# Counting the steps past the threshold on ScalarE with summed signs, in a spiking layer with attention behind it

## The chip, the cores and the metric

One core of one Trainium2 chip runs the whole kernel. The metric is the device time of one execution in microseconds (us). Before the change it is 286.62 us, the median of 3 runs (286.34 to 286.76).

## What is computed

x has the shape (2, 2048, 512), cond (2, 512). The first layer is a chain over the 2048 time steps, for each batch and each of the 512 features by itself:

```python
rates = jax.nn.relu(inputs) * DT            # DT = 0.001
def step(voltage, rate_t):
    spikes = voltage
    for _ in range(4):
        voltage = voltage + rate_t
        spikes = jnp.floor(voltage)
        voltage = voltage - spikes
    return (voltage, spikes)
# scan over time from initial_state; x = x + all_spikes / DT
```

The second layer adds an attention on x with 16 heads whose query is one vector per batch and head, so that the same output row is added to every time step of a batch; its weights are Wq, Wk, Wv, Wt and Wo, and a mask whose rows are all equal blanks keys.

## The kernel before

**Units.** The 2 x 2048 x 512 values are worked on feature-major in 32 units: batch b, a chunk c of 512 time steps (four chunks per batch), and a group g of 128 features (four groups). Unit u is (b * 4 + c) * 4 + g; two units are a pair h. A rate is so small that a voltage passes 1 at most once in a chunk. So a unit is done with one scan over 1024 values (each rate twice, added twice: the voltage after each second substep), and then with finding the one time step in which the voltage passes 1: `count` (L726) counts the places of the path at or past 1; a table `left` that holds 512, 511, ... 0 is compared with that count, and the equal place is the step. `voltage_before` (L746) picks the voltage before it into vprev, `rate_at` (L753) its rate into rstar, `mark_step` (L737) writes a one-hot row, `rates_after` (L760, called by late) keeps the rates behind it. For the pair together, eight small instructions on 128x2 (`first_add`, `wrap`, `next_add`, L773 to L789) go through the four substeps of that one time step; `spike_height` (L796) and `add_spikes` (L832) add the spike to xT. `start_bits`, `start_top` and `start_low` (L805 to L822) put the voltage left over into the unit's rates, so that `carry` on ScalarE (L536) can sum them with its accumulator: that sum, vend, is the start voltage of the same features in the next chunk. Chunk 3 of a batch carries nothing (pairs 6, 7, 14 and 15).

**VectorE's order** is written by hand in half(h), which runs for h = 0 to 15: the two scans of pair h, its counts and what hangs on them, the small instructions and spikes of pair h - 1 in between, `between(h)` with one piece of the attention's middle at some h (mid_q(0) at 9, mid_scores(0) at 11, mid_max(0) at 12, mid_share(0) at 13, mid_comb(0) at 14, mid_o(0) at 15), and the first small instructions of pair h. scan_path(u) waits for vend of unit u - 4, that is for carry(h - 2).

**ScalarE's order** is also a list: pair_evict(h) (L520, L527) writes from PSUM the doubled rates of a unit into a ring of 8 slots and its x into xT; carry(h); weight_evict for the transposed weights; `A_evict` and `back_evict` (L546, L550, L506), which belong to a chunk's way back to time-major; square_masks (L612), a test that the mask's rows are equal; and the middle of the attention (mid_y_rows to mid_row).

**TensorE** transposes x into the banks pin (pair_in(h)), and for each finished chunk back(b, c) makes the product with U (pAP), transposes the chunk back to time-major (pbk), and adds into pY. mid_y, mid_w, mid_exp, mid_sum, mid_tot, mid_z, pe_row_parts and row_sum are the middle of a batch's attention. keep_busy issues filler matmuls in batch 1's middle only.

**GpSimd** writes the start voltage of a unit in front of its path (unit_start, L468), compares the mask's rows (compare_masks, L482, once per chunk of batch 0) and makes all of batch 0's and half of batch 1's last additions of the output row (add_rows, L454). SyncE issues the loads in order; load_x(1, c) waits for the square of mask slice c.

Behind the last pair VectorE runs mid_q(1), then a list of linked instructions, each waiting for the one before, that test that the shortcuts hold (goods, good, goodall, L974 to L988), then mid_scores(1). If a test fails, a general path behind the launch's main part computes all of it another way; TensorE brings goodall together (L1197) ahead of mid_exp(1).

## Time and profile before

| | |
|---|---|
| median of 3 runs | 286.62 us (286.34 to 286.76) |
| profiled execution, its own time | 285.71 us |
| its span, first to last instruction | 284.0 us |
| busy, TensorE matmul | 152.3 us (54%) |
| busy, VectorE | 241.8 us (85%) |
| busy, ScalarE | 143.4 us (50%) |
| busy, GpSimd | 79.5 us (28%) |
| mean granted TensorE clock | 0.742 of full |

All times in the profile are from the start of the span of that one execution. PE is TensorE, PEld its weight loads, DVE VectorE, ACT ScalarE, POOL GpSimd, SP SyncE. Instructions on one engine overlap a little at their ends, so the distance between two starts says more than a duration. The time in brackets behind a row is the engine's idle time before it, and what ended it.

### The profile page before, as it was taken

What the parts mean: (1) busy time and instruction counts of PE and PEld (TensorE: products, weight loads), DVE (VectorE), ACT (ScalarE), POOL (GpSimd) and SP (SyncE); (2) the same over time, 40 slices, a digit from 0 to 9 for tenths busy, and PEclk for the clock granted to TensorE, in tenths of its full rate; (3) what the DMA queues carried; (4) which work ended last, traced back from release to release, by engine and by line L of the source; (5) the groups of instructions that cost most, each with busy time, mean ns of one, the idle gap of its engine ahead of it and who ended that gap; (6) DMA issues with size and microseconds to landing.
All of it is one profiled execution on the core that took longest, in us unless ns stands there. A gap on an engine that the chain in (4) does not pass through costs nothing.

```text
span 284.0 us, 3540 instructions
## 1 busy us (share of the span) xinstructions
PE 152.3 (54%) x1131; PEld 102.9 (36%) x1131; DVE 241.8 (85%) x538; ACT 143.4 (50%) x215; POOL 79.5 (28%) x88
## 2 busy tenths in 40 slices
PE   3698698472375206720748202872446778998000
PEld 2487597342352104410422101631324544545000
DVE  1999989999999999999999999999999932610970
ACT  4725968848881949470461726891953342122000
POOL 5070000700070127701000000010124059920980
PEclk9999955666757557555886855799595899999755
DMA  6999921600300040040000000000000003650581
GB/s 166 383 408 405 372 90 62 235 2 0 121 28 0 0 148 3 1 136 12 0 2 0 1 0 0 3 0 1 0 2 0 0 3 148 258 187 2 213 318 67
DMA packets 13703, 26.82 MB, mean 94 GB/s; under 512 B 616, under 2 KB 2800, under 8 KB 13168
## 3 DMA queue, kind: packets, MB, share of 16 engines
q1 hardware_dynamic: 13680, 26.55, 25.7%
q8 instruction: 10, 0.16, 0.2%
q14 instruction: 13, 0.11, 0.1%
HBM read 18.16 MB, written 8.39 MB: 93 GB/s over the span
## 4 chain that ended last, share of the span: by engine, by line
DVE 39%; issue 30%; POOL 11%; ACT 7%; PE 5%; DMA 3%; SPq 1%; DVEq 1%; POOLq 1%; ACTq 0%
DVE arena L720 14%; POOL xn L454 11%; DVE arena L760 5%; DVE arena L753 4%; DVE xT L832 3%; ACT arena L536 3%; DVE vpre L789 3%; DMA xT<-in_L_cond_Wt_dram 3%; PE pM L1149 2%; DVE arena L726 2%; DVE arena L737 2%; PE pbk L209 2%; ACT arena L520 1%; DVE arena L746 1%; DVE nvlt L783 1%
## 5 line engine op out<-in xcount | busy, mean ns | idle before, releaser
L536 ACT ACTIVATE arena<-arena 128x2056 uint8<-128x2056 f32 x24 | 46.0, 1917 | 36.6 <-DVE arena L822 35.4
L720 DVE TENSOR_TENSOR_SCAN arena<-arena,vend 128x1024 f32<-128x1024 f32 x24 | 60.3, 2526 | 1.2 <-ACT arena L536 1.1
L468 POOL COPY arena<-vend 128x1 f32<-128x1 f32 x24 | 9.7, 406 | 141.7 <-ACT arena L536 141.7
L209 PE MATMUL pbk<-ident,xT 128*128 128x128 f32 x192 | 38.9, 361 | 12.6 <-ACT woT L506 6.5
L520 ACT ACTIVATE arena<-pin 128x1024 f32<-128x1024 f32 x32 | 33.1, 1033 | 16.3 <-PE pin L209 16.3
L454 POOL TENSOR_TENSOR xn<-xn,arena 128x512 f32<-128x512 f32 x24 | 33.2, 1421 | 22.4 <-ACT arena L606 22.4
L209 PEld LDWEIGHTS pbk<-ident,xT 128*128 128x128 f32 x192 | 30.4, 187 | 19.6 <-ACT woT L506 6.7
L209 PE MATMUL pin<-ident,xn 128*128 128x128 f32 x128 | 29.1, 394 | 13.0 <-ACT xT L527 11.3
L209 PEld LDWEIGHTS pin<-ident,xn 128*128 128x128 f32 x128 | 23.0, 209 | 23.6 <-issue 18.7
L220 PE MATMUL pAP<-xT,U 128*32 128x128 f32 x256 | 13.9, 387 | 23.1 <-DVE xT L832 23.0
L746 DVE SCALAR_TENSOR_TENSOR arena<-arena,cnt 128x513 f32<-128x513 f16 x32 | 24.1, 754 | 0.2
L753 DVE SCALAR_TENSOR_TENSOR arena<-arena,cnt 128x512 f32<-128x512 f16 x32 | 23.9, 747 | 0.0
L832 DVE SCALAR_TENSOR_TENSOR xT<-arena,spk,xT 128x512 f32<-128x512 bf16 x32 | 22.6, 749 | 0.6
L720 DVE TENSOR_TENSOR_SCAN arena<-arena,vinit 128x1024 f32<-128x1024 f32 x8 | 18.6, 2344 | 4.4 <-ACT arena L520 4.4
L726 DVE TENSOR_SCALAR_CACHE_REDUCE arena<-arena 128x512 f32<-128x512 f32 x32 | 21.7, 680 | 0.0
L506 ACT COPY xn<-pbk 128x512 f32<-128x512 f32 x32 | 17.8, 591 | 3.8 <-PE pbk L209 3.6
L220 PEld LDWEIGHTS pAP<-xT,U 128*32 128x32 f32 x256 | 10.1, 155 | 26.5 <-DVE xT L832 25.0
L527 ACT COPY xT<-pin 128x512 f32<-128x512 f32 x32 | 19.1, 595 | 0.0
L783 DVE SCALAR_TENSOR_TENSOR nvlt<-vpre 128x2 f32<-128x2 f32 x64 | 18.4, 287 | 0.8
L482 POOL TENSOR_TENSOR xn<-xn,arena 128x2048 int32<-128x2048 int32 x4 | 18.5, 4633 | 1.0 <-DVE arena L903 1.0
L760 DVE SCALAR_TENSOR_TENSOR arena<-arena,cnt 128x512 f32<-128x512 f16 x24 | 17.8, 748 | 0.0
L1000 DVE TENSOR_TENSOR xn<-xn,arena 128x512 f32<-128x512 f32 x8 | 12.4, 1617 | 3.5 <-ACT arena L606 3.5
(129 smaller groups left out, 233.7 us busy)
## 6 DMA issues: line engine op xcount, KB each, us to landing
xn<-in_x_dram SPq DMA_DIRECT2D x7, 1024.0 KB, 7.8
xn<-in_mask_SxS_bk_dram SPq DMA_DIRECT2D x4, 1024.0 KB, 14.4
out_dram<-xn SPq DMA_DIRECT2D x4, 1024.0 KB, 4.3
out_dram<-xn SPq DMA_DIRECT2D x7, 512.0 KB, 2.8
xn<-in_x_dram SPq DMA_DIRECT2D x4, 256.0 KB, 3.9
xT<-in_L_cond_Wt_dram SPq DMA_DIRECT2D x1, 1024.0 KB, 7.9
xT<-in_L_cond_Wq_dram SPq DMA_DIRECT2D x1, 1024.0 KB, 12.1
wk_sb<-in_L_cond_Wk_dram SPq DMA_DIRECT2D x1, 1024.0 KB, 21.4
```

Of the source, the lines that this page charges most:

```text
L209: last = nc.tensor.transpose(dst[:, i * P:(i + 1) * P], s, ident[:, :])
L220: last = nc.tensor.matmul(pAP[slab(t), 0:P], U[:, g, b, :], xT[:, slot, g, t * P:(t + 1) * P], start=(g == 0), stop=(g == G - 1))
L454: nc.gpsimd.tensor_tensor(xn[:, b * NT + t, :], xn[:, b * NT + t, :], orow, ALU.add).then_inc(s_add, 1)
L520: nc.scalar.activation(rate_of(u).rearrange("p (n two) -> p n two", two=2), pin[u % 2][:, :].unsqueeze(2).to_broadcast([P, CHUNK, 2]), ACT ...
L536: nc.scalar.activation(spilt, rest_of(u).unsqueeze(2).to_broadcast([P, CHUNK + 2, SUB]), ACT.Copy, accum_out=vend[:, u // G, u % G:u % G + ...
L720: nc.vector.tensor_tensor_scan(path[:, u % 2, 2:PATH], rate_of(u), rate_of(u), begin, ALU.add, ALU.add).then_inc(s_path, 1)
L726: nc.vector.tensor_scalar(path[:, u % 2, 2:PATH:2], path[:, u % 2, 3:PATH:2], 1.0, None, ALU.is_ge, ALU.add, accum_out=steps_of(u)).then_i ...
L746: nc.vector.scalar_tensor_tensor(path[:, u % 2, 0:PATH:2], left[:, 0:CHUNK + 1], steps_of(u), path[:, u % 2, 1:PATH:2], ALU.is_equal, ALU. ...
L753: nc.vector.scalar_tensor_tensor(rate_of(u)[:, 1::2], left[:, 0:CHUNK], steps_of(u), rate_of(u)[:, 0::2], ALU.is_equal, ALU.mult, accum_ou ...
L760: nc.vector.scalar_tensor_tensor(rate_of(u)[:, 1::2], left[:, 0:CHUNK], steps_of(u), rate_of(u)[:, 0::2], ALU.is_lt, ALU.mult).then_inc(s_ ...
L783: nc.vector.scalar_tensor_tensor(nvlt[:, :], vpre[:, :], 1.0, vpre[:, :], ALU.is_ge, ALU.subtract).then_inc(s_chain, 1)
L832: nc.vector.scalar_tensor_tensor(xs, hot[:, u % G, 0:CHUNK], spk[:, u % G:u % G + 1], xs, ALU.mult, ALU.add).then_inc(s_x1T, 1)
```

## The change

- ScalarE does the count: an activation Sign over the 512 voltages of a unit with the bias -0.99999994 and the accumulator (sum of signs) into signs[:, u]. The table left holds 512, 510, ... -512 for it. VectorE's count goes.
- ScalarE's list: evictions come one pair ahead and are woven between the counts, as count, evict, count, evict (counts_and_evicts(h, h + 1)); squares, A_evict and back_evict of some chunks change their place against the carries.
- The ring of rates has 6 slots in place of 8. vprev, spk and the new left_off have a column for each unit, so that two waits on VectorE go.
- half(h) without the counts is woven anew: rate_at and mark_step of the second unit come ahead of spike_height and add_spikes.
- TensorE's list: pair_in comes one pair later against the rest, back(1, 1) comes ahead of pair_in(15) and mid_tot(0), back(1, 2) ahead of mid_z(0); back_A of chunk (1, 1) waits for s_f, the Exp in mid_part(0).
- The tests get a tighter bound for the rates and six more linked instructions: vprev below 1, and that a unit whose signs say "passed" is one whose voltage fell.

The core of the diff:

```diff
-    ARENA = 13230
-    RING = 8
+    ARENA = 11174
+    RING = 6
...
+    RATE_MAX = 0.249
+    BELOW_ONE = 0.999999940395355224609375
...
-                nc.gpsimd.iota(left_ii, pattern=[[-1, CHUNK + 2]], base=CHUNK, channel_multiplier=0).then_inc(s_iota, 1)
+                nc.gpsimd.iota(left_ii, pattern=[[-2, CHUNK + 2]], base=CHUNK, channel_multiplier=0).then_inc(s_iota, 1)
...
+                def counts_and_evicts(h, pair):
+                    for i in range(PAIR):
+                        count(PAIR * h + i)
+                        if pair < UNITS // PAIR:
+                            evict(PAIR * pair + i)
...
+                def count(u):
+
+                    act.wait_ge(s_path, u + 1)
+                    if u == 0:
+                        act.wait_ge(s_const, 3)
+                    nc.scalar.activation(path[:, u % 2, 2:PATH:2], path[:, u % 2, 3:PATH:2], ACT.Sign,
+                                         bias=below[:, :], accum_out=signs[:, u:u + 1]).then_inc(s_cnt, 1)
...
-                def count(u):
-
-                    dve.wait_ge(s_path, u + 1)
-                    nc.vector.tensor_scalar(path[:, u % 2, 2:PATH:2], path[:, u % 2, 3:PATH:2], 1.0, None, ALU.is_ge,
-                                            ALU.add, accum_out=steps_of(u)).then_inc(s_cnt, 1)
...
-                    count(u)
+                    voltage_before(u)
                     if h:
                         next_add(h - 1, 2)
-                    voltage_before(u)
+                    rate_at(u)
                     if h:
                         wrap(h - 1, 3)
-                    rate_at(u)
+                    mark_step(u)
                     if h:
                         start_bits(h - 1)
-                    mark_step(u)
+                    voltage_before(u + 1)
                     if h:
                         start_top(h - 1)
-                    count(u + 1)
+                    rate_at(u + 1)
                     if h:
                         start_low(h - 1)
-                    voltage_before(u + 1)
+                    mark_step(u + 1)
                     if h:
                         spike_height(h - 1)
                         add_spikes(u - 2)
                         add_spikes(u - 1)
-                    rate_at(u + 1)
-                    mark_step(u + 1)
                     between(h)
...
+                link(nc.vector.tensor_scalar(goods[:, 0:UNITS], vprev[:, :], 1.0, None, ALU.is_lt))
+                link(nc.vector.tensor_reduce(good[:, 4:5], goods[:, 0:UNITS], AX, ALU.min))
+                link(nc.vector.tensor_scalar(crossed[:, :], signs[:, :], float(-CHUNK), None, ALU.is_gt))
+                link(nc.vector.tensor_tensor(goods[:, 0:UNITS], vprev[:, :], left_off[:, :], ALU.add))
+                link(nc.vector.scalar_tensor_tensor(goods[:, 0:UNITS], goods[:, 0:UNITS], 0.0, crossed[:, :],
+                                                    ALU.is_gt, ALU.is_equal))
+                link(nc.vector.tensor_reduce(good[:, 5:6], goods[:, 0:UNITS], AX, ALU.min))
...
+                    if k == NC + 1:
+                        pe.wait_ge(s_f, 1)
```

ScalarE's list behind carry(2), as it now reads (the list before is in the functions printed above):

```diff
                 carry(2)
+                counts_and_evicts(4, 5)
                 weight_evict(woT, USE_WO)
-                square_masks(1)
                 carry(3)
-                pair_evict(7)
+                counts_and_evicts(5, 6)
                 A_evict(0, 1)
                 back_evict(0, 1)
                 carry(4)
-                pair_evict(8)
-                square_masks(2)
+                counts_and_evicts(6, 7)
+                square_masks(1)
                 carry(5)
-                pair_evict(9)
+                counts_and_evicts(7, 8)
                 A_evict(0, 2)
                 back_evict(0, 2)
-                pair_evict(10)
+                square_masks(2)
+                counts_and_evicts(8, 9)
                 square_masks(3)
-                pair_evict(11)
                 A_evict(0, 3)
                 back_evict(0, 3)
+                counts_and_evicts(9, 10)
```

**The order on ScalarE, from the Exp of mid_exp(0) back to the carry before it and on to the next carry.** L536 (L555) is a carry, L520 and L527 (L531 and L538) an eviction, L545 a count, L577 (L596) the Exp, L546, L550 and L506 (L565, L569, L512) the A and back evictions of chunk (1, 0). Before:

```order
L536 ACTIVATE arena,vend<-arena 128x2056 x2
L577 ACTIVATE arena,psum_rows<-arena,nmx 128x512
L580 COPY pT<-pY 128x512
L520 ACTIVATE arena<-pin 128x1024
L527 COPY xT<-pin 128x512
L520 ACTIVATE arena<-pin 128x1024
L527 COPY xT<-pin 128x512
L546 COPY A_rows<-pAP 128x128
L550 COPY A_sb<-pAP 128x128
L506 COPY xn<-pbk 128x512 x4
L536 ACTIVATE arena,vend<-arena 128x2056 x2
```

Now:

```order
L555 ACTIVATE arena,vend<-arena 128x2056 x2
L545 ACTIVATE arena,signs<-arena,below 128x512
L531 ACTIVATE arena<-pin 128x1024
L538 COPY xT<-pin 128x512
L545 ACTIVATE arena,signs<-arena,below 128x512
L531 ACTIVATE arena<-pin 128x1024
L538 COPY xT<-pin 128x512
L596 ACTIVATE arena,psum_rows<-arena,nmx 128x512
L599 COPY pT<-pY 128x512
L565 COPY A_rows<-pAP 128x128
L569 COPY A_sb<-pAP 128x128
L512 COPY xn<-pbk 128x512 x4
```

The Exp stood directly behind the carry; it now stands behind two counts, each of which waits for a scan, and behind two evictions.

**The order on TensorE around the share matmul of mid_tot(0)** (L1106, now L1125). L209 on pin is pair_in, L220 the product of a back, L227 its product into pY, L234, L241 and L1119 are mid_z(0). Before:

```order
L209 MATMUL pin<-ident,xn 128x128 x8
L1106 MATMUL pM<-share,same_all 128x1
L220 MATMUL pAP<-xT,U 32x128 x16
L209 MATMUL pbk<-ident,xT 128x128 x4
L1047 MATMUL pAP<-ident,A_rows 128x128
L209 MATMUL pbk<-ident,xT 128x128 x12
L227 MATMUL pY<-xn,A_sb 32x512 x4
L234 MATMUL pM<-comb,rows 128x32 x4
L241 MATMUL pM<-wvT,vec 32x128 x16
L1119 MATMUL pM<-ident,rows 128x128
```

Now:

```order
L214 MATMUL pin<-ident,xn 128x128 x8
L1125 MATMUL pM<-share,same_all 128x1
L225 MATMUL pAP<-xT,U 32x128 x16
L214 MATMUL pbk<-ident,xT 128x128 x4
L1066 MATMUL pAP<-ident,A_rows 128x128
L214 MATMUL pbk<-ident,xT 128x128 x12
L232 MATMUL pY<-xn,A_sb 32x512 x4
L239 MATMUL pM<-comb,rows 128x32 x4
L246 MATMUL pM<-wvT,vec 32x128 x16
L1138 MATMUL pM<-ident,rows 128x128
```

The rows are alike, but the back between the share and mid_z(0) was that of chunk (1, 1) and is now that of chunk (1, 2), since back(1, 1) has moved ahead of the pin transposes (pair 15) in the first row.

## Rows read from the trace of the kernel before

**Rows 1.** The page, parts 1 and 2: busy times; granted TensorE clock in 40 slices.
```profile
PE 152.3 (54%) x1131; PEld 102.9 (36%) x1131; DVE 241.8 (85%) x538; ACT 143.4 (50%) x215; POOL 79.5 (28%) x88
PEclk9999955666757557555886855799595899999755
```

**Rows 2.** The page, part 4: the chain that ended last, by engine.
```profile
DVE 39%; issue 30%; POOL 11%; ACT 7%; PE 5%; DMA 3%; SPq 1%; DVEq 1%; POOLq 1%; ACTq 0%
```

**Rows 3.** Timeline of VectorE, half 10: start us, us, engine, line, operation, tiles.
```profile
149.85 2.35 DVE L720 TENSOR_TENSOR_SCAN arena<-arena,vend 128x1024 f32<-128x1024 f32 x1
...
154.48 0.68 DVE L726 TENSOR_SCALAR_CACHE_REDUCE arena<-arena 128x512 f32<-128x512 f32 x1
...
155.20 0.76 DVE L746 SCALAR_TENSOR_TENSOR arena<-arena,cnt 128x513 f32<-128x513 f16 x1
...
162.67 2.35 DVE L720 TENSOR_TENSOR_SCAN arena<-arena,vend 128x1024 f32<-128x1024 f32 x1
```

**Rows 4.** Timeline of ScalarE in the same half, its carries and evictions.
```profile
157.83 1.92 ACT L536 ACTIVATE arena<-arena 128x2056 uint8<-128x2056 f32 x1 [5.59 <-DVE arena L822]
159.65 0.19 ACT L536 ACTIVATION_READ_ACCUMULATOR arena<-arena 128x1 f32 x1
...
161.85 1.00 ACT L520 ACTIVATE arena<-pin 128x1024 f32<-128x1024 f32 x1
...
163.22 1.03 ACT L520 ACTIVATE arena<-pin 128x1024 f32<-128x1024 f32 x1
```

**Rows 5.** Timeline of ScalarE, mid_exp(0).
```profile
175.39 0.72 ACT L577 ACTIVATE arena<-arena,nmx 128x512 f32<-128x512 f32 x1 [0.63 <-DVE nmx L917]
...
177.41 0.59 ACT L580 COPY pT<-pY 128x512 f32<-128x512 f32 x1 [1.21 <-PE pY L209]
```

**Rows 6.** Timeline of ScalarE: a square, and two sets of A_evict and back_evict.
```profile
32.63 2.02 ACT L612 ACTIVATE xn<-xn,ones 128x2048 f32<-128x2048 int32 x1
...
53.77 0.30 ACT L546 COPY A_rows<-pAP 128x128 f32<-128x128 f32 x1
...
57.45 0.59 ACT L506 COPY xn<-pbk 128x512 f32<-128x512 f32 x1 [0.27 <-PE pbk L209]
...
181.03 0.31 ACT L546 COPY A_rows<-pAP 128x128 f32<-128x128 f32 x1
...
185.13 1.92 ACT L536 ACTIVATE arena<-arena 128x2056 uint8<-128x2056 f32 x1 [0.54 <-DVE arena L822]
```

**Rows 7.** VectorE's scans (L720): ns min/median/max, and what they waited for.
```profile
L720 DVE TENSOR_TENSOR_SCAN arena<-arena,vend x24: 2339/2348/6636, 36.7 to 217.9; 128x1024 f32<-128x1024 f32 x24
...
  ACT arena L536: 1.1, 1
```

**Rows 8.** Timeline of TensorE: pY product, A products, batch 1's combine and turned row.
```profile
58.18 1.93 PE L227 MATMUL pY<-xn,A_sb 128*32 128x512 f32 x8 [0.77 <-ACT xn L506]
...
179.01 1.94 PE L220 MATMUL pAP<-xT,U 128*32 128x128 f32 x32
...
230.12 1.08 PE L220 MATMUL pAP<-xT,U 128*32 128x128 f32 x32
...
255.23 1.08 PE L234 MATMUL pM<-comb,rows 128*128 128x32 f32 x8
...
258.08 0.33 PE L1119 MATMUL pM<-ident,rows 128*128 128x128 f32 x1
```

**Rows 9.** Timeline of VectorE, half 15: its first scan and mid_o(0).
```profile
215.56 2.35 DVE L720 TENSOR_TENSOR_SCAN arena<-arena,vend 128x1024 f32<-128x1024 f32 x1
...
226.48 0.28 DVE L937 TENSOR_TENSOR qsel<-pM,headmask 128x128 f32<-128x128 f32 x1
```

**Rows 10.** Timeline of VectorE: a test, and the first instruction of mid_scores(1).
```profile
240.87 1.02 DVE L977 TENSOR_SCALAR goods<-rstar 128x32 f32<-128x32 f32 x1
...
246.53 0.74 DVE L914 COPY_PREDICATED arena<-arena,pS 128x512 f32<-128x512 uint8 x1 [1.80 <-PE pS L255]
```

**Rows 11.** Timeline of GpSimd: twelve of the sixteen additions of add_rows(0).
```profile
235.66 14.82 POOL L454 TENSOR_TENSOR xn<-xn,arena 128x512 f32<-128x512 f32 x12
```

119 lines of the change are left out of this document (60 added, 59 removed).

## The prediction

> **What bounds the kernel now.** I read the page's busy times first: VectorE is busy 85% of the span, ScalarE 50% [rows 1]. The chain that ended last gives VectorE 39% and most of its "issue" share too, since between two overlapping VectorE instructions the chain shows "issue" [rows 2]. So from about 10 to 230 us the kernel is one VectorE queue: sixteen calls of half(h), each handling one pair of units. I call S the start of the first scan of a half. Then I read one undisturbed half on VectorE: it takes 12.8 us from S to the next S, and in it a count costs 0.72 us from its start to the start of voltage_before behind it [rows 3]. Then ScalarE in the same half: it waits 5.6 us for start_low (L822), then runs the two carries, each 2.0 us from start to the accumulator's end, and then evicts a unit in 1.4 us [rows 4]. The reader is to see one thing in these two groups: ScalarE has room, but its room lies before start_low, and the next half's first scan needs the first carry's vend. Behind 230 us the chain is one long ping-pong through the second batch's middle to the last additions, and there every delay is paid in full.
>
> **What the change takes off VectorE.** Thirty-two counts go. A count costs 0.72; about 0.07 of it hid the small next_add or start_low behind it, which now stands alone. So 0.65 each, 1.3 per half, 16 x 1.3 = 20.8 us. A half without a wait lasts 11.5.
>
> **What it puts on ScalarE.** No row shows Sign; the nearest is Exp with a pointer bias and an accumulator on 128x512: 0.72, and 0.2 more for the accumulator read [rows 5]. The bounds are 0.6 (a plain copy of 512, [rows 6]) and 1.0 (Relu of 1024, [rows 4]); I take 0.8, free for the next instruction after 0.7. The order on ScalarE is now count(u), evict, count(u+1), evict. count(u) can start at S+2.4, when the first scan is written; voltage_before(u) stands at S+4.6, so it is hidden. The second scan is written at S+4.7; count(u+1) is done at 5.5, and VectorE wants it at 6.5: hidden, by 0.9. After the second evict ScalarE is free at S+6.8 (4.7 + 0.7 + 1.4). This is the step that decides: evictions that used to run straight behind the carries, while VectorE was still in its scans, are now held back behind the second scan. Whatever ScalarE has between there and the carries (call it X) must be over by 11.5 - 2.0 = S+9.5, or the next scan waits. So 2.7 us are free, and the rest of X is a wait on VectorE.
>
> **The waits, half by half.** A set of A_evict and back_evict took 4.2 us with TensorE at its lower clock level and 3.6 with it mostly at the upper one [rows 6]; four weight evictions alone are the 4.2 less its first 1.0, 3.2; at the upper level 2.7. A square is 2.0 [rows 6].
> Half 1: X is the wqT evictions and a square, 4.7: wait 2.0, of which 1.1 is there today [rows 7]; +0.9.
> Halves 2 and 4: X 3.2; +0.5 each, 1.0.
> Halves 3 and 5: X 4.2; +1.5 each, 3.0.
> Half 6: X 2.0, but the half is 1.0 shorter (no rates_after for chunk 3); +0.3.
> Halves 7 and 8 have no carry to serve; halves 10, 11 and 14 have X of 2 or less: 0.
> Half 9: A_evict(0,3) can't begin before half 8 has added its spikes (S8+9.6) and the A product ran (1.9); its set ends at S8+15.2, which is S9+3.9. count(18) is just in time. But evict(20) waits for pair_in(10), which TensorE now has behind back(0,3) with its pY product: the transposes end at S9+6.1, the evict at 7.5, count(19) at 8.3 where 6.5 was wanted: +1.9. Then mid_y_rows starts at 9.6, and the combine, heads and turn behind it take 0.6 + 3.2 [rows 8], so mid_q(0) waits until 13.5, where VectorE arrives at 11.6: +1.8. Together 3.7.
> Half 12: mid_exp(0) now stands behind counts 24 and 25 and both evictions (S+6.8). From the Exp's start to the end of the four transposes it takes 2.0 [rows 5], then back(1,0)'s A product 1.9 [rows 8], the set 3.5, the carry 2.0: 16.2 against 12.0 (mid_max is in this half); +4.2.
> Half 13: back(1,1) is now ahead of carry(12), and its A product waits for mid_part's Exp (the new wait on s_f, since pAP holds the column that Exp reads): 6.8 + 0.3 + 1.1 + 3.5 + 2.0 = 13.7 against 11.5; +2.2.
> Half 15: on TensorE back(1,2) is now ahead of mid_z(0), and on ScalarE A_evict(1,2) is behind count(31), free at S+5.4. The set 4.2, 0.2, the pY product 1.9, then combine, heads and the turned row 3.2 [rows 8]: s_ot at S+15.0. Today VectorE reaches mid_o(0) at S+10.9 without a wait [rows 9]; less 1.3 it is there at 9.6. +5.4, and the last pair's chain and spikes are queued behind it.
> Sum of waits: 0.9 + 1.0 + 3.0 + 0.3 + 3.7 + 4.2 + 2.2 + 5.4 = 20.7. Against 20.8 saved the scan phase ends where it ends today, about 230 us.
>
> **Edits that I cost at nothing.** The ring of six: evict(u) needs rate_at and the carry of unit u-6, three halves back, and that carry is ahead of it on ScalarE anyway; the two units less would cost only if a carry were over two halves late. Wider vprev, spk and left_off take away waits that were never last. The squares of slices 1 to 3 move up to two halves later and so do the loads of batch 1 on SyncE's queue behind them; they are wanted tens of us later, and would cost a wait at pair_in(10) only if they slipped by two more halves. compare_masks still stretches a VectorE instruction to 6.6 where 2.3 is normal [rows 7], as today; one comparison falls in each chunk of batch 0. The memset of below is 0.1 under a load.
>
> **The further guard.** Six linked instructions are added on VectorE between mid_q(1) and mid_scores(1). Today VectorE finishes there 1.8 us before the scores are in [rows 10]. The tensor_scalar on 128x32 took 1.02 though it is tiny: GpSimd is running its sixteen additions at 14.82/12 = 1.23 each at that time [rows 11], and each such tensor_scalar ends with one of them; the reductions between are not held. Of the six, two are tensor_scalars. The other two that aren't reductions have two SBUF inputs, as the scan has, which GpSimd's comparison stretched by 4.3 [rows 7]. So four are held, 4 x 1.23 = 4.9, less the 1.8: +3.1. The lower bound, if only the two tensor_scalars are held, is 2 x 1.23 + 2 x 0.2 for the others = 2.9, less 1.8: +1.1.
> The Trainium skill (SBUF — State Buffer, section "SBUF: two separate sides") says that GpSimd and VectorE take a shared port pair as an exclusive lock, VectorE for operations in a two-port mode or with two SBUF inputs, and that the loser blocks fully. By that rule all four are held and the term is the upper one; by the tensor_scalar rows alone it would be the lower one. The scan's row agrees with the rule.
>
> **Sum.** -20.8 + 20.7 + 3.1 = +3.0 us. The profiled execution took 285.71 (span 284.0), so 288.7 by it; it lies 0.9 under the median of 286.62, and against that median the forecast is 289.6. About 0.2%, 0.6 us, is what this kernel's measurement can tell from no change.
>
> **Rivals.**
> (a) TensorE is granted its upper level where I took the lower. Place: halves 3, 5, 9, 12 and 15. Price: the A product is 1.1 instead of 1.9, a set 3.5 instead of 4.2, the pY product 1.1 instead of 1.9 [rows 6, 8]: 0.7 + 0.7 + 0.9 + 1.4 + 1.5 = 5.2, ending at 284.4, faster than before. For it: the level is at or near full from 180 to 200 and after 220 [rows 1]. Against: it was at half wherever TensorE had waited some 4 us, and these sets now begin behind such waits. It decides from about 60% of the places. Chance 0.15.
> (b) The waits on ScalarE don't come, because counts and sets interleave better than I drew: then the scan phase ends 20 us earlier, about 269. Against it: every wait above is in the program order of one queue. Chance 0.05.
> (c) The guard costs its lower bound: 287.6. Chance 0.15.
> (d) TensorE idles some 3 us before the guard's verdict reaches it, since the matmul that reads goodall stands ahead of the 14 fillers; its clock falls and fillers, transposes and the z product run at half level: 2 to 4 us more, about 292.6. The Trainium skill (TensorE: Matmul & The Clock Gate, section "Part 1: The HAM clock gate") says that idleness brings the lower level back. Chance 0.1.
> The forecast itself has 0.55.
>
> **How the numbers follow.** The predicted time is the forecast's, 289.6. Steps of half a us in ten waits make it uncertain by 2 to 3 on either side. The range 283.0 to 293.5 takes in (a), (c), (d) and the bounds of the guard and of Sign; (b) and the tails are left out. Faster: (b), most of (a), a little of the forecast: 0.2. Within 0.2%: the edges of (a), (c) and the forecast: 0.08. Slower: 0.72.
>
> **What would show it.** VectorE's time a half should be 11.5 where nothing waits (10, 11). Its idle time before the scan should be put down to the carries on ScalarE, about 4 us in half 12 and 2 in half 13; idle before mid_o(0) about 5, before mid_q(0) about 2. ScalarE's idle time before the carries should be nearly gone in halves with a set. mid_scores(1) should start without idle time right behind goodall, some 3 us later against mid_q(1) than today. It is wrong if Sign takes over 1 us, if scans don't wait in halves 12 and 13, or if the new comparisons take 0.2 each.

## The result and the profile after

| | before | changed |
|---|---|---|
| median of the runs, us | 286.66 | 299.07 |
| lowest and highest, us | 286.34, 286.76 | 297.16, 301.71 |
| the profiled execution, us | 285.71 | 297.95 |
| its span, us | 284.0 | 296.2 |
| its mean granted TensorE clock | 0.742 | 0.688 |

One of the changed kernel's four executions (301.71), and one of guard_on_before's below, ran in a slower state; without them the medians are 297.95 and 287.89, and every difference between kernels below is taken from these two.

The change makes the kernel slower: the ratio is 1.041, with a 95% interval of 1.034 to 1.048. The forecast was 289.6, in a range that ended at 293.5. So the direction was right and the size was not: 3.0 us were forecast for the profiled execution and 12.2 came.

The page of the changed kernel: busy times, granted clock in 40 slices, and the chain that ended last by engine.

```profile
PE 157.0 (53%) x1131; PEld 106.6 (36%) x1131; DVE 226.4 (76%) x480; ACT 169.4 (57%) x279; POOL 78.6 (27%) x89
...
PEclk9985558657755555558675955899577599789855
...
DVE 25%; issue 22%; PE 20%; ACT 17%; POOL 11%; DMA 1%; POOLq 1%; DVEq 0%; SPq 0%; ACTq 0%
```

Against [rows 1, 2]: VectorE has 15 us less to do and ScalarE 26 more. In the chain VectorE's share falls from 39 to 25%, and TensorE's rises from 5 to 20. Part of that rise was forecast (the sets for which scans wait hold transposes of TensorE), and part was not; the rows further down show which products.

VectorE in half 10, where nothing waits (start us, us, engine, line, operation, tiles), to be held against [rows 3]:

```profile
149.48 2.35 DVE L741 TENSOR_TENSOR_SCAN arena<-arena,vend 128x1024 f32<-128x1024 f32 x1
...
154.12 0.75 DVE L759 SCALAR_TENSOR_TENSOR arena<-arena,signs 128x513 f32<-128x513 f16 x1
...
160.99 2.35 DVE L741 TENSOR_TENSOR_SCAN arena<-arena,vend 128x1024 f32<-128x1024 f32 x1
```

The half lasts 11.51 us, where it lasted 12.82: 1.3 less, as forecast. The counts on ScalarE (L545, ns minimum/median/maximum):

```profile
L545 ACT ACTIVATE arena<-arena,below x32: 753/768/805, 9.2 to 220.1; 128x512 f32<-128x512 f32 x32
L545 ACT ACTIVATION_READ_ACCUMULATOR arena<-arena,below x32: 184/187/210, 9.8 to 220.8; 128x1 f32 x32
```

0.77 us, where 0.8 was taken. Next, what VectorE (and ScalarE's counts) waited for, from the list of waits: us in total, times, longest us.

```profile
ACT arena L545 <- DVE arena L741: 31.2, 19, 6.8
...
DVE qsel L918 <- PE pM L1091: 15.8, 2, 12.3
DVE arena L741 <- ACT arena L555: 14.0, 8, 4.6
...
DVE qsel L947 <- PE pM L1138: 8.6, 2, 5.3
```

The scans' wait for the carries was 1.1 us in all [rows 7] and is 14.0 now. The first line says why: ScalarE stands 31 us before counts that wait for scans, with evictions and sets queued behind it (the forecast had that too, as its waits half by half). This is ScalarE in half 12, the longest of the scans' waits:

```profile
180.52 0.58 ACT L538 COPY xT<-pin 128x512 f32<-128x512 f32 x1
180.99 0.73 ACT L596 ACTIVATE arena<-arena,nmx 128x512 f32<-128x512 f32 x1
...
184.92 0.27 ACT L565 COPY A_rows<-pAP 128x128 f32<-128x128 f32 x1 [1.31 <-PE pAP L225]
...
188.74 1.92 ACT L555 ACTIVATE arena<-arena 128x2056 uint8<-128x2056 f32 x1
```

The Exp of mid_exp(0) starts at S12 + 6.8 (S12 is 174.16), as forecast, and the carry at S12 + 14.6, 0.4 behind the forecast; the next scan starts 16.7 after S12.

Now TensorE, in batch 0's serial middle, around the last additions, and behind the verdict (in brackets, idle time before it and what ended it):

```profile
142.47 1.92 PE L239 MATMUL pM<-same,rows 128*128 128x32 f32 x8 [3.76 <-ACT rows L577]
144.69 1.93 PE L246 MATMUL pM<-wqT,vec 128*32 128x128 f32 x32 [0.30 <-ACT vec L581]
...
231.00 1.94 PE L1145 MATMUL pS<-woT,ocol 128*32 128x512 f32 x8 [0.70 <-DVE ocol L948]
233.64 2.08 PE L1153 MATMUL pS<-pT,same 128*128 128x512 f32 x2 [0.70 <-ACT pT L619]
235.65 1.94 PE L225 MATMUL pAP<-xT,U 128*32 128x128 f32 x32
...
256.59 0.59 PE L1216 MATMUL pAP<-goodall,ones 128*128 128x1 f32 x2 [3.69 <-DVE goodall L1005]
257.04 3.23 PE L1026 MATMUL pin<-ident 128*128 128x128 f32 x14
```

The A product at 235.65 is the one at 230.12 in [rows 8]: 1.94 us, where the same 32 matmuls took 1.08. That is the lower of the two clock levels (1.2 GHz) in place of the upper (2.4 GHz). The same holds for every row of this fence: each takes 1.6 to 1.9 times what the same product takes elsewhere in this trace or, for the last two, in the kernel before (0.38 and 1.73).

Last, VectorE's added tests and what follows them:

```profile
251.51 0.98 DVE L996 TENSOR_SCALAR crossed<-signs 128x32 f32<-128x32 f32 x1
252.53 1.20 DVE L997 TENSOR_TENSOR goods<-vprev,left_off 128x32 f32<-128x32 f32 x1
253.76 1.19 DVE L998 SCALAR_TENSOR_TENSOR goods<-goods,crossed 128x32 f32<-128x32 f32 x1
...
256.48 0.73 DVE L924 COPY_PREDICATED arena<-arena,pS 128x512 f32<-128x512 uint8 x1
...
260.51 0.28 DVE L931 TENSOR_REDUCE rows<-pM 1x32 f32<-1x128 f32 x1 [2.39 <-PE pM L1110]
```

Four of the six added operations take 1.0 to 1.2 us, the reductions 0.19. The scores' first instruction has no idle time before it any more [rows 10], and the turned maximum then waits 2.39 us for TensorE (0.36 in the kernel before).

**Where 12.2 us of span come from.** Half 15's first scan starts at 215.40 (215.56 before, 211.4 forecast), and mid_o(0) at 230.33, 3.9 later than before and than forecast. From there to the A product of back(1, 3) it takes 5.32 where it took 3.64, and that product and the transposes behind it take 1 more: 2.7. The guard delays the scores by 3.4 more, the slow fillers the exponentials by 2.4. Behind that all rows stand 12.3 later than before.

The time of mid_o(0) needs a second look, as the clock comes back at different times in the same code. In this execution the value projection ahead of it has only its heads product (and the turned row behind it) at the lower level:

```profile
225.18 1.07 PE L232 MATMUL pY<-xn,A_sb 128*32 128x512 f32 x8 [0.77 <-ACT xn L512]
...
227.56 1.90 PE L246 MATMUL pM<-wvT,vec 128*32 128x128 f32 x32 [0.30 <-ACT vec L611]
```

In the profiled executions of no_guard, tests_late and fillers_first (below), whose code is the same up to here, the same pY product takes 1.93 or 1.94 us, and VectorE's wait for mid_o(0) is 7.1 us in all three, where it was 5.3 here. This is no_guard's:

```profile
230.46 0.29 DVE L947 TENSOR_TENSOR qsel<-pM,headmask 128x128 f32<-128x128 f32 x1 [7.14 <-PE pM L1131]
```

### The profile page after: what moved, and what is told of

Read it like the earlier page. It is cut to its first block, busy times and chain, and to the rows that moved or that the text cites. A ratio compares the mean times of both kernels' runs of the same rounds, so it can differ in the third digit from the quotient of the medians.

```text
span 296.2 us, 3536 instructions
## 1 busy us (share of the span) xinstructions
PE 157.0 (53%) x1131; PEld 106.6 (36%) x1131; DVE 226.4 (76%) x480; ACT 169.4 (57%) x279; POOL 78.6 (27%) x89
## 4 chain that ended last, share of the span: by engine, by line
DVE 25%; issue 22%; PE 20%; ACT 17%; POOL 11%; DMA 1%; POOLq 1%; DVEq 0%; SPq 0%; ACTq 0%
DVE arena L741 15%; POOL xn L460 11%; PE pbk L214 7%; ACT arena L555 6%; ACT arena L531 4%; PE pM L1177 2%; DVE arena L759 2%; ACT xT L538 2%; PE pS L260 2%; DVE nvlt L797 2%; PE pAP L225 2%; ACT arena L545 1%; DVE arena L773 1%; PE pM L246 1%; DVE arena L766 1%
## 5 line engine op out<-in xcount | busy, mean ns | idle before, releaser
L741 DVE TENSOR_TENSOR_SCAN arena<-arena,vend 128x1024 f32<-128x1024 f32 x24 | 64.6, 2705 | 14.1 <-ACT arena L555 14.0
L214 PE MATMUL pbk<-ident,xT 128*128 128x128 f32 x192 | 42.5, 384 | 13.3 <-ACT woT L512 4.6
L474 POOL COPY arena<-vend 128x1 f32<-128x1 f32 x24 | 8.3, 344 | 152.7 <-ACT arena L555 152.7
L555 ACT ACTIVATE arena<-arena 128x2056 uint8<-128x2056 f32 x24 | 46.0, 1917 | 2.3 <-DVE arena L834 1.2
L545 ACT ACTIVATE arena<-arena,below 128x512 f32<-128x512 f32 x32 | 24.7, 772 | 31.8 <-DVE arena L741 31.2
L214 PEld LDWEIGHTS pbk<-ident,xT 128*128 128x128 f32 x192 | 33.5, 202 | 20.7 <-issue 4.9
L531 ACT ACTIVATE arena<-pin 128x1024 f32<-128x1024 f32 x32 | 32.3, 1009 | 5.1 <-PE pin L214 5.1
L214 PE MATMUL pin<-ident,xn 128*128 128x128 f32 x128 | 27.5, 380 | 9.6 <-ACT xT L538 7.8
L214 PEld LDWEIGHTS pin<-ident,xn 128*128 128x128 f32 x128 | 21.9, 200 | 20.1 <-issue 13.6
L766 DVE SCALAR_TENSOR_TENSOR arena<-arena,signs 128x512 f32<-128x512 f16 x32 | 28.3, 884 | 0.0
L759 DVE SCALAR_TENSOR_TENSOR arena<-arena,signs 128x513 f32<-128x513 f16 x32 | 23.9, 748 | 2.3 <-ACT arena L545 2.3
L512 ACT COPY xn<-pbk 128x512 f32<-128x512 f32 x32 | 18.4, 589 | 4.9 <-PE pbk L214 4.1
L1066 PE MATMUL pAP<-ident,A_rows 128*128 128x128 f32 x8 | 3.3, 412 | 30.3 <-ACT A_rows L565 30.3
L538 ACT COPY xT<-pin 128x512 f32<-128x512 f32 x32 | 18.4, 576 | 0.0
L773 DVE SCALAR_TENSOR_TENSOR arena<-arena,signs 128x512 f32<-128x512 f16 x24 | 17.8, 747 | 0.0
```

The source lines that it names most:

```text
L214: last = nc.tensor.transpose(dst[:, i * P:(i + 1) * P], s, ident[:, :])
L531: nc.scalar.activation(rate_of(u).rearrange("p (n two) -> p n two", two=2), pin[u % 2][:, :].unsqueeze(2).to_broadcast([P, CHUNK, 2]), ACT ...
L538: nc.scalar.copy(xT[:, k % SLOTS, g, :], pin[u % 2][:, :]).then_inc(s_xT, 1)
L545: nc.scalar.activation(path[:, u % 2, 2:PATH:2], path[:, u % 2, 3:PATH:2], ACT.Sign, bias=below[:, :], accum_out=signs[:, u:u + 1]).then_i ...
L555: nc.scalar.activation(spilt, rest_of(u).unsqueeze(2).to_broadcast([P, CHUNK + 2, SUB]), ACT.Copy, accum_out=vend[:, u // G, u % G:u % G + ...
L741: nc.vector.tensor_tensor_scan(path[:, u % 2, 2:PATH], rate_of(u), rate_of(u), begin, ALU.add, ALU.add).then_inc(s_path, 1)
```

## Experiments

All times are medians of device us; "before" is the kernel before, run on the same chip beside each group. The changed kernel itself was not run again beside them, and its three comparable executions lie 3.0 us apart (297.16 to 300.19). So a difference of 1 or 2 us against its 297.95 says little by itself, and the profiled executions are compared place by place too.

| kernel | us | before | ratio and 95% interval |
|---|---|---|---|
| guard_on_before | 289.48 | 285.82 | 1.013, 1.004 to 1.023 |
| no_guard | 293.15 | 285.82 | 1.028, 1.021 to 1.034 |
| tests_late | 293.40 | 285.82 | 1.027, 1.021 to 1.033 |
| fillers_first | 296.68 | 285.82 | 1.038, 1.032 to 1.043 |
| z_first | 294.02 | 286.68 | 1.026, 1.021 to 1.032 |
| carries_12_13 | 292.92 | 286.68 | 1.025, 1.019 to 1.030 |
| reordered | 280.55 | 286.68 | 0.980, 0.974 to 0.985 |
| reordered_tests_late | 277.26 | 286.68 | 0.968, 0.961 to 0.974 |
| counts_back | 285.78 | 285.97 | 1.000, 0.996 to 1.004 |
| before_tests_late | 286.21 | 285.97 | 1.001, 0.997 to 1.005 |
| spin_0 | 292.01 | 285.97 | 1.021, 1.012 to 1.029 |
| best | 277.68 | 285.97 | 0.968, 0.961 to 0.976 |
| spin_9 | 296.18 | 285.83 | 1.036, 1.029 to 1.043 |
| spin_all | 289.36 | 285.83 | 1.011, 1.007 to 1.015 |

The theory under test, T1 in the expectations: counts in ScalarE's one queue hold back its evictions and carries, and the idle time that this and the guard leave on TensorE brings its lower clock into products that are on the path. The rivals blame the guard alone, the counts' own price on ScalarE, or TensorE as a bound in itself.

**The guard, five ways.** no_guard takes its six operations out of the change:

```diff
-                link(nc.vector.tensor_scalar(goods[:, 0:UNITS], vprev[:, :], 1.0, None, ALU.is_lt))
...
-                link(nc.vector.tensor_reduce(good[:, 5:6], goods[:, 0:UNITS], AX, ALU.min))
```

> The change without the six operations of the further guard (so the two tests on the state before the crossed step and on its wraps are left out); all else stays. T1 (guard and clock together 5.8 us, the rest of the loss is the order of ScalarE's list and TensorE's clock in the serial stretches): 299.1 - 5.8 = 293.3, so still 6 to 7 us above the kernel before. Rival 1, the guard is the loss: 286 to 288. Rival 2, the guard costs its length alone: 295.7. In the trace: the half loop ends as in the change (last additions near 234 us), the scores of batch 1 near 253 us, and the fillers behind them at 1.7 us for 14 and not 3.2.

293.15, T1's figure within 0.2, and 4.8 less than the change. From mid_q(1) to the end its profiled execution is 5.8 us shorter: 3.4 up to the scores (the guard), and 2.4 behind them (the clock). TensorE there, the verdict's matmul and the 14 fillers:

```profile
253.46 0.38 PE L1209 MATMUL pAP<-goodall,ones 128*128 128x1 f32 x2
253.70 1.73 PE L1019 MATMUL pin<-ident 128*128 128x128 f32 x14
```

Nothing is idle before the matmul, and the fillers take 1.73 and not 3.23. The other 7 us of the loss are still there, so the guard is not all of it.

fillers_first leaves the guard and fills TensorE's wait for it:

```diff
                 mid_w(1)
+                keep_busy(1, 28)
+                mid_exp(1)
                 pe.wait_ge(s_gd, 1)
                 nc.tensor.matmul(ps_bad, ones[:, :].to_broadcast([P, P]), goodall[:, :], start=True, stop=True).then_inc(s_badp, 1)
-                mid_exp(1)
                 mid_sum(1)
```

> The change with TensorE's fillers of batch 1 (28 more) and the transposes of the exponentials put ahead of the verdict's matmul, so that TensorE works through the wait for the tests. T1 (2.4 us of the loss are TensorE's lower clock behind that wait, 3.69 us of idleness): 296.7, with fillers and transposes at full speed. Rival, the clock there is lower whatever runs just before it: 299 and the rows at 3.2 us for 14 as now. A third way: the 28 fillers end later than the wait and cost up to 1.5 us: 298 to 300.

296.68 is T1's figure, but only 1.3 less than the change, which these executions can't tell from nothing. The trace can. The 28 added fillers and the 14 old ones now run as one:

```profile
255.02 4.80 PE L1026 MATMUL pin<-ident 128*128 128x128 f32 x42
259.66 0.27 PE L1110 MATMUL pM<-ident,mx 128*1 128x128 f32 x1
```

42 in 4.80 are 0.11 us each, where the change needed 0.23 each. So the clock term is real. From the scores to the end this execution takes 1.6 us less than the change, and not 2.4: the transpose of the maximum stands 2.6 us behind the scores' start, where it was 3.6 in the change and 1.7 in no_guard, since the fillers end some 0.9 too late. That is the third way of the expectation, on top of T1's.

tests_late moves all the tests instead:

```diff
+                mid_scores(1)
+                mid_max(1)
+                mid_share(1)
                 link(nc.vector.tensor_scalar(goods[:, 0:B * G], vinit[:, :, :].rearrange("p b g -> p (b g)"), 1.0,
...
                 nc.vector.tensor_reduce(goodall[:, :], good[:, :], AX, ALU.min).then_inc(s_gd, 1)
-                mid_scores(1)
-                mid_max(1)
-                mid_share(1)
```

and the verdict's matmul on TensorE goes behind mid_tot(1).

> The change with all tests (old and new) moved behind mid_share(1) on VectorE, and the verdict's matmul behind mid_tot(1) on TensorE. T1: the guard leaves the path, and so does the time of the old tests as far as scores and maximum do not wait for anything else: 5.8 us or more off, 293 or less (if the old eight tests also go, 5 more: 288); but TensorE waits for the verdict behind mid_tot, so it may lose up to 2 again. Rival (scores of batch 1 end late whatever stands ahead of them, near 252 us, and the old tests are hidden): 293 to 294. Rival (mid_share's readers were hidden behind the tests, nothing gained): 299.

293.40, the same as without the guard. From mid_q(1) to the end it takes 44.3 us, 5.7 less than in the change (50.0) and as long as in the kernel before (44.4). So the place of the tests costs 5.7 us, their presence nothing, and the figure is that of the rival that holds the old eight for hidden. before_tests_late makes the same move in the kernel before.

> The kernel before with its eight tests moved behind mid_share(1), the verdict's matmul behind mid_tot(1), and nothing of the change. T1 (the tests of before are hidden beside TensorE's scores of batch 1, and only the six added ones stick out): 285 to 286.7, no gain above 1.5. Rival (the tests were on the path before too): 281 to 283.

286.21 against 285.97: nothing. The old eight tests were hidden, as [rows 10] say with their 1.8 us of idle time; the added six are what no longer fits.

guard_on_before puts the guard alone into the kernel before:

```diff
+                link(nc.vector.tensor_scalar(goods[:, 0:UNITS], rates, 1.0, None, ALU.is_lt))
+                link(nc.vector.tensor_reduce(good[:, 4:5], goods[:, 0:UNITS], AX, ALU.min))
+                link(nc.vector.tensor_scalar(ends, rates, -1.0, None, ALU.is_gt))
+                link(nc.vector.tensor_tensor(goods[:, 0:UNITS], rates, rates, ALU.add))
+                link(nc.vector.scalar_tensor_tensor(goods[:, 0:UNITS], goods[:, 0:UNITS], -1.0, ends,
+                                                    ALU.is_gt, ALU.is_equal))
+                link(nc.vector.tensor_reduce(good[:, 5:6], goods[:, 0:UNITS], AX, ALU.min))
```

> The kernel before with six more operations of the same forms and sizes in the chain of tests, and nothing else of the change (what they test is always true). T1 (the guard costs its own time and the time that TensorE's clock then costs): in the trace of the change its six operations take 3.4 us (2.2 in the forecast's lower bound) and the fillers behind the verdict's matmul start at the lower clock for another 2.4, so 286.6 + 5.8 = 292.4, ratio 1.020. Rival, the guard costs only its length because TensorE's clock depends on what came long before: 290.0, ratio 1.012. Rival, hidden: 286.6. The row to read is the fillers' (14 in 1.73 us before, 3.23 in the change).

T1 expected 292.4, the rival 290.0, and 289.48 came (287.89 by its three comparable executions): here T1 missed. The trace shows why, on TensorE:

```profile
248.88 0.38 PE L1206 MATMUL pAP<-goodall,ones 128*128 128x1 f32 x2 [2.21 <-DVE goodall L997]
249.13 1.72 PE L1018 MATMUL pin<-ident 128*128 128x128 f32 x14
```

TensorE was idle 2.21 us and kept its clock, where in the change it was idle 3.69 and lost it. Other runs line up with these: TensorE idle 2.13 in reordered and its clock kept; idle 2.85 in carries_12_13, 3.30 in spin_0, 3.41 in z_first and 3.71 in spin_9, and fallen (2.7 us and more for the fillers). That the length of the idle time decides is not shown, though. In both runs that kept the clock, the w product (pY) just before the scores ran at the lower level (1.94 us, against 1.06 or 1.07 in all that lost it), so they also differ in what came before, which is the rival's reason. The comparable times of guard_on_before reach from 287.31 to 291.06, so the clock may not fall the same way in each of them; only the profiled one can be seen. The guard's own price can be read from mid_q(1) on: the scores begin 9.9 us behind it, and 6.9 in the kernel before (239.64 to the 246.53 of [rows 10]). That is 3.0, where the change paid 3.4; the difference is the first of the old tests, which took 1.17 us in the change and 0.73 here.

**TensorE's clock in the serial places.** spin_0 adds transposes of the identity that nobody reads, and nothing else:

```diff
+                pe.wait_ge(s_xT, UNITS)
+                spin(14)
-                back(1, 2)
+                back_A(1, 2)
+                spin(28)
+                back_tiles(1, 2)
+                back_Y(1, 2)
                 mid_z(0)
+                spin(4)
                 pe_row_parts(0)
+                spin(6)
                 row_sum(0)
```

> The change with transposes of the identity that nobody reads put into TensorE's idle time around batch 0's value projection (14 ahead of back_A(1, 2), 28 behind it, 4 ahead of row parts, 6 ahead of the row sum), nothing else. T1 (TensorE's lower clock there follows from its idleness and is on the path): combine, heads, row parts, row sum and A(1,3) at the upper clock (1.1 us each and not 1.9 to 2.1), 2.6 to 4 us off: 295 to 296.5. Rival (the clock does not answer to such work, or the products are hidden behind VectorE): 299. A third way (the fillers hold up the products behind them): over 299.

292.01, 5.9 less than the change and more than T1's 4. TensorE, to be held against the changed kernel's rows at 231.00, 233.64 and 235.65:

```profile
225.11 1.08 PE L246 MATMUL pM<-wvT,vec 128*32 128x128 f32 x32 [0.30 <-ACT vec L611]
...
227.61 1.07 PE L1149 MATMUL pS<-woT,ocol 128*32 128x512 f32 x8 [0.27 <-DVE ocol L948]
...
229.38 1.13 PE L1157 MATMUL pS<-pT,same 128*128 128x512 f32 x2
230.58 1.08 PE L225 MATMUL pAP<-xT,U 128*32 128x128 f32 x32
```

All at the upper level, and the A product of back(1, 3) 5.1 us earlier. Of that, 1.5 came before any of the fillers ran (half 14 began at 202.97 and not 204.49, the first filler at 209.97), which is one execution against another; 3.6 lie between the first scan of half 15 (213.89) and the A product, and 1.0 in and behind it. So the fillers gave back 4.6 us against this execution of the change: the 2.7 behind mid_o(0), and 1.9 of the wait ahead of it, which is down to 3.4. Against no_guard, tests_late and fillers_first, with their longer wait at mid_o(0), the same stretch is 6.8 to 6.9 shorter. Work that computes nothing makes the kernel faster, so this part of the loss is the clock.

spin_9 does the same in half 9 (its transposes go to pS, free at that time):

```diff
+                spin(34, pS)
                 mid_y(0)
```

> The change with 34 transposes of the identity that nobody reads ahead of batch 0's combine on TensorE (mid_y(0), half 9), nothing else. There TensorE waits 3.76 us for rows of Y and then runs combine and heads in 1.92 and 1.93 us. T1 (half 9's 2.3 us over the forecast are the lower clock): combine and heads in 1.1 each, VectorE's wait at mid_q(0) down from 3.58 to 2 or less, and 1.6 to 2.5 us off: 296.5 to 297.5. Rival (the two products are late because ScalarE's copies of Y are): the two at the upper clock, yet the wait at mid_q above 3 and the time at 299.

296.18, 1.8 less than the change, which again the trace has to bear out. TensorE, and VectorE at mid_q(0):

```profile
141.64 1.08 PE L239 MATMUL pM<-same,rows 128*128 128x32 f32 x8
143.02 1.08 PE L246 MATMUL pM<-wqT,vec 128*32 128x128 f32 x32 [0.30 <-ACT vec L581]
```

```profile
144.85 0.29 DVE L918 TENSOR_TENSOR qsel<-pM,headmask 128x128 f32<-128x128 f32 x1 [1.74 <-PE pM L1095]
```

The wait at mid_q(0) falls from 3.58 to 1.74, where the forecast had 1.8, and half 9 lasts 15.3 us (131.52 to 146.82), where it had 15.5. Of the 2.5 saved, 0.7 lie before the combine, at a voltage_before that waited 0.91 us and waits 0.19 now; the fillers stand behind that, so it is one execution against another. The other 1.8 are the clock. The rival (late copies of ScalarE) would have left the wait.

spin_all has the three sets of fillers together.

> The change with the fillers of spin_9, spin_0 and fillers_first together, nothing else moved. T1 (what the forecast of 289.6 lacked is TensorE's lower clock in the three serial places: half 9, batch 0's value projection with A(1,3), and behind the verdict's matmul): 2 + 7 + 2.4 off, 287 to 290, the forecast's own time within 2. Rival (the gains overlap, as a higher clock in one place is paid for with a lower one in a later place): 291 or more.

289.36: 8.6 less than the change, where the single ones sum to 9.0 (1.8 + 5.9 + 1.3). So by the times the gains add up, within what can be told. TensorE in its trace shows one place where the clock was lower for once, at mid_y(1) and mid_w(1), whose products run at 1.08, 1.08 and 1.07 in the change:

```profile
235.97 1.29 PE L239 MATMUL pM<-same,rows 128*128 128x32 f32 x8 [0.69 <-ACT rows L577]
237.57 1.93 PE L246 MATMUL pM<-wqT,vec 128*32 128x128 f32 x32 [0.30 <-ACT vec L581]
```

They put mid_q(1) 10.9 us behind the A product of back(1, 3), where spin_0 has 9.5: 1.4 us. z_first, carries_12_13 and reordered have the same slow heads product (1.93 or 1.94) at this place without any added filler. What decides it there stays open.

That 289.36 is the forecast's 289.6 to a few tenths is partly luck: the fillers also lift products that the forecast had priced at the lower level.

**The order.** z_first moves one step ahead of another, on TensorE and on ScalarE:

```diff
-                back(1, 2)
                 mid_z(0)
+                back(1, 2)
...
                 counts_and_evicts(15, 16)
-                A_evict(1, 2)
-                back_evict(1, 2)
                 mid_z_cols(0)
                 mid_z_heads(0)
+                A_evict(1, 2)
+                back_evict(1, 2)
```

> The change with one step moved: the value projection of batch 0 (mid_z(0)) stands ahead of back(1, 2) on TensorE and on ScalarE. T1 (ScalarE's and TensorE's lists, not the counts' own price, hold VectorE at mid_o(0): 5.33 us in the change): mid_o(0) starts 2 to 3 us earlier, and row parts, row sum and A(1,3) behind it come at the upper clock or not: 294 to 297, and 292 if the clock comes back too. Rival, the counts ahead of it on ScalarE are what is late: 298 to 300, the wait at mid_o(0) as before.

294.02, 3.9 less than the change: VectorE reached mid_o(0) at 223.54 without a wait, 6.8 us earlier than in the change (1.4 of them already at the start of half 15), but the A product of back(1, 3) came only 3.5 earlier, behind back(1, 2) on TensorE. The forecast's term for half 15, 5.4, was this wait.

carries_12_13 changes ScalarE's list alone:

```diff
-                counts_and_evicts(12, 13)
                 mid_exp(0)
+                counts_and_evicts(12, 13)
+                carry(11)
                 A_evict(1, 0)
                 back_evict(1, 0)
-                carry(11)
                 counts_and_evicts(13, 14)
                 mid_part(0)
+                carry(12)
                 A_evict(1, 1)
                 back_evict(1, 1)
-                carry(12)
```

> The change with ScalarE's list of halves 12 and 13 in another order: the exponentials of batch 0 ahead of counts 12, carry(11) and carry(12) ahead of the evictions of A and back for (1,0) and (1,1). T1: the scans of halves 12 and 13 begin without their waits (4.63 and 2.1 to 2.2 us in the change), 4 to 6 off the loop, of which half 15's wait may take back 1 to 2: 294 to 296. Rival (TensorE, which needs those evictions, ends the loop late in any order): 298 to 300, the time turns up again as a wait of mid_o(0).

292.92, 5.0 less than the change and under T1's 294 to 296, but not for T1's reason alone. Half 12 lasts 11.99 us and not 16.68, with no wait. Yet voltage_before then waits for counts that stand behind the sets:

```profile
193.29 0.77 DVE L759 SCALAR_TENSOR_TENSOR arena<-arena,signs 128x513 f32<-128x513 f16 x1 [1.38 <-ACT arena L545]
...
208.56 0.76 DVE L759 SCALAR_TENSOR_TENSOR arena<-arena,signs 128x513 f32<-128x513 f16 x1 [2.73 <-ACT arena L545]
```

Halves 12 to 14 together last 40.07 where they lasted 41.24: of 4.7 saved in half 12, 3.5 are given back in 13 and 14. So the new order gains 1.2 there. Of the rest, another 1.2 came before half 12, where the code is the same, and 0.8 to 0.9 in each of three later places: up to mid_o(0) and behind the scores, both with more products at the upper level, and between mid_q(1) and the scores. One wait in a full queue turned into another.

reordered therefore moves all of them: carries ahead of sets, each pair_in one place earlier against back, and mid_z(0) ahead of back(1, 2). Its core:

```diff
                 pair_in(4)
-                back(0, 0)
                 pair_in(5)
+                back(0, 0)
...
                 counts_and_evicts(3, 4)
+                carry(2)
                 A_evict(0, 0)
                 back_evict(0, 0)
...
-                carry(2)
```

> The change with each carry ahead of the sets and evictions that stand beside it on ScalarE, the projections (pair_in) one place earlier against back on TensorE, and mid_z(0) ahead of back(1, 2); guard and counts as they are. T1 (counts off VectorE are worth 1.3 us per half once ScalarE's list lets them be, and TensorE stays busier): the waits at the scans go from 14.0 us in all to 3 or less; span of the loop down by 10 or more: 285 to 289 with the guard's 3.4 in it. Rival 1 (ScalarE's load is what is late: it is busy too much for any order): waits stay above 8 and the time at 295 or more. Rival 2 (TensorE's fillers and back steps become the bound at mid_q and mid_o): 290 to 295.

280.55, below T1's 285 to 289 and 2% under before (ratio 0.974 to 0.985), with the guard where the change has it. VectorE's scans in its list of waits:

```profile
DVE arena L759 <- ACT arena L545: 4.1, 7, 1.7
...
DVE arena L741 <- ACT arena L555: 2.7, 2, 2.5
```

14.0 us of waits for carries are 2.7. ScalarE was never loaded beyond what the halves allow; what held the kernel was the order of the lists. ScalarE's and TensorE's were changed together, so how much each of them brings isn't shown. T1's figure was some 5 us too high; it had no term for what a busier TensorE gives back, but no run here splits that off.

> As reordered, and all tests behind mid_share(1) on VectorE, the verdict's matmul behind mid_tot(1) on TensorE. T1: 5 to 6 under reordered (280 to 283), as the same move gave 5.7 on the change. Rival (in reordered the tests run while the scores of batch 1 are still on their way, and are hidden): the same as reordered.

277.26, the fastest of these kernels, 3.2% under before. Against reordered that is 3.3 us, where T1 expected 5 to 6: in reordered TensorE kept its clock, so only the guard's own 3 us was left to gain. The last additions and GpSimd behind them, and one of the added tests:

```profile
218.15 1.42 DVE L844 SCALAR_TENSOR_TENSOR xT<-arena,spk,xT 128x512 f32<-128x512 bf16 x2
...
242.32 0.19 DVE L1001 SCALAR_TENSOR_TENSOR goods<-goods,crossed 128x32 f32<-128x32 f32 x1
```

```profile
220.42 19.71 POOL L460 TENSOR_TENSOR xn<-xn,arena 128x512 f32<-128x512 f32 x16 [8.50 <-ACT arena L625]
```

GpSimd's additions end at 240.13 and the tests begin at 240.17. The same instruction that took 1.19 us beside them takes 0.19 now.

counts_back keeps all of this and puts the counts back on VectorE:

```diff
+                def count(u):
+                    dve.wait_ge(s_path, u + 1)
+                    nc.vector.tensor_scalar(path[:, u % 2, 2:PATH:2], path[:, u % 2, 3:PATH:2], 1.0, None, ALU.is_ge,
+                                            ALU.add, accum_out=steps_of(u)).then_inc(s_cnt, 1)
```

> The kernel of reordered_tests_late with the counts back on VectorE (the compare of before, in the place it had), and the ring, the order of ScalarE's and TensorE's lists and the late tests kept. T1 (the counts are worth what the new order lets through): VectorE's loop is as long as before, its last additions near 230 us and not 219.6, so 286 to 289. Rival (the gain of reordered_tests_late comes from its order and not from the counts): 277 to 281.

285.78 against 285.97, the time of before, and 0.2 under T1's lower end. Its last additions run to 229.7:

```profile
228.26 1.42 DVE L840 SCALAR_TENSOR_TENSOR xT<-arena,spk,xT 128x512 f32<-128x512 bf16 x2
```

So the order, the ring of six and the late tests together are worth nothing without the counts' move. With the counts on ScalarE the same kernel is 3% faster: in that order the move of the counts is worth 8.5 us by the medians and 9.4 by the ratios (the two ran on different chips), of the 20.8 that leave VectorE. The idea of the change is sound, and its order hid that.

best adds a carry moved ahead in half 10 and 24 fillers ahead of batch 0's value projection.

```diff
                 counts_and_evicts(10, 11)
-                mid_w(0)
                 carry(9)
+                mid_w(0)
...
                 mid_tot(0)
+                pe.wait_ge(s_xT, UNITS)
+                spin(24)
                 mid_z(0)
```

> The kernel of reordered_tests_late with carry(9) ahead of batch 0's w copies on ScalarE (scan of half 11 waits 2.5 us there), and 24 transposes that nobody reads ahead of batch 0's combine on TensorE (it and the heads run at the lower clock, 1.92 and 1.93 us). T1: 2.5 and up to 1.8 off 277.3, so 273 to 275. Rival (what halves 11 and 15 give back, half 12's scores or the later serial part take): 277.

277.68, nothing gained: the rival's 277. The scan of half 11 no longer waits and starts 0.4 earlier, but half 11 then lasts 16.2 us where it lasted 13.2, so half 12 starts 2.7 later. The fillers did bring batch 0's heads product from 1.93 to 1.08 us, but VectorE had no wait at mid_o(0) to lose.

## Why the prediction was wrong, step by step

**Right.** A half without a wait is 11.5 (11.51). Sign is 0.77 for 0.8. Scans wait in halves 12 (4.6, and a half of 16.7 for 16.2) and 13 (2.0, and a half of 13.65 for 13.7), and six more scan waits came within 0.5 us of their terms. The sum of waits was about the sum of savings: the loop of the changed kernel gains nothing, and reordered and counts_back show that the order takes it.

**Luck.** mid_o(0) comes at S + 14.9 for 15.0, but two errors cancel in it. The pY product was priced at 1.9 and took 1.07, and combine, heads and turned row were priced at 3.2 and took 4.1. In the three executions of the same code where all of them ran at the lower level it came at S + 16.7.

**The step that failed: "the combine, heads and turn behind it take 0.6 + 3.2 [rows 8]", with no clock term behind it in the serial stretch.** The 3.2 was read from batch 1, where TensorE runs fillers and has its upper level, and was set into half 9, where TensorE waits first. In the change it takes 5.0 there (from 142.47 to the end of the turned row at 147.47). Half 9 lasted 17.8 for 15.5. Of these 2.3, 1.8 are the products and 0.5 their later start. spin_9 shows that the 1.8 are clock: the wait and the half are the forecast's once TensorE is kept busy. The same omission has a second half: the forecast ended its working at mid_o(0) and took for granted that row parts, row sum and A(1, 3) run as before. They had the upper level before because TensorE came out of back(1, 2); in the change it came out of waits of 9.5 and 3.8 us, and the stretch cost 2.7 more. spin_0 gives that back.

**Rival (d) came true on top of the forecast and not in its place.** It had a chance of 0.1, and 2 to 4 us. The measured 2.4 are in its range, but a chance of 0.1 was far too low, since the forecast itself made VectorE late by 3.1 and so made TensorE idle. no_guard shows the 2.4, and fillers_first gives back 1.6 of them. The Trainium skill (TensorE: Matmul & The Clock Gate, section "Part 1: The HAM clock gate") has idleness bring the lower level back; by that rule, which stood beside the rival, the trace agrees, with 3.69 us idle and 14 fillers in 3.23 and not 1.73.

**Rival (a) was the wrong sign of the same thing.** It let TensorE have the upper level in more places; it got it in fewer. The mean granted clock fell from 0.742 to 0.688 in the profiled executions; as the kernel before has means of 0.682 to 0.755 by itself, it is the single products and not this mean that show it.

**The guard** cost 3.4 for 3.1, and 3.0 by itself in the kernel before. Its six operations took the 4.9 us of the forecast (250.28 to 255.21). All four non-reductions were held by GpSimd's additions, as forecast. The rule of the Trainium skill (SBUF — State Buffer, section "SBUF: two separate sides") that an operation with two SBUF inputs takes the lock agrees with 1.20 and 1.19 us beside the additions against 0.19 behind them; by the bound with two held operations the guard would have cost 1.1.

**The miss in sum.** The forecast for the profiled execution, 288.7, is short of 297.95 by 9.3 us: 2.3 in half 9, 1.3 in the halves before it, 0.3 in halves 12 to 15, 2.7 in the stretch behind mid_o(0), 0.3 in the guard and 2.4 behind it. So 6.9 of the 9.3 (1.8 in half 9, 2.7 and 2.4) are TensorE's lower clock. Of the 1.3 ahead of half 9 a good part is one execution against another: in the eight other kernels whose code is the same up to there, these halves are 0.0 to 1.1 us shorter, 0.7 on average. The rest wasn't tested.

## What to carry to other kernels

Work moved into an in-order queue costs what it makes the queue's other work wait for: draw up, for each step behind it, whether it now stands behind an event that it didn't need, and move these steps in the same edit, or the saving on the relieved engine is only idle time. A product's duration belongs to the place where it was read: before using it elsewhere, ask what TensorE does just ahead of it in the changed order, and price the serial products behind a new wait at their slow duration as well as at their fast one. Where such idle time can't be avoided, a few matmuls that nobody reads can give it back (in spin_0 5.9 us by the times, for 52 transposes).

## What the runs showed of the hardware

The clock can drop in a stretch with little idle time: in spin_all, z_first, carries_12_13 and reordered batch 1's heads product took 1.93 or 1.94 us behind idle gaps of under 1 us each, in spin_0 it took 1.08 with the same neighbours. And it need not come back at the same place in two executions of the same code: batch 0's pY product of chunk (1, 2) took 1.07 us in the change and 1.93 or 1.94 in three kernels that are the same up to there, which moved mid_o(0) by 1.8 us.
